# Expert numbers for TensorE: four packed into a word and loaded ahead of the tile loop, in place of a reload of sixteen registers every sixteen tiles

**Trace summary.** The page is one execution under the profiler, slowest core; times in us unless marked ns, Lnnn a source line. Parts: engine busy times, 40 slices in busy tenths (PEclk is TensorE's granted clock), DMA queues, the critical chain, the costliest instruction groups (busy, mean ns, idle before and its releaser), DMA issues.

```text
span 781.2 us, 14111 instructions
## 1 busy us (share of the span) xinstructions
PE 600.9 (77%) x4045; PEld 480.6 (62%) x4045; DVE 511.7 (65%) x1554; ACT 356.5 (46%) x1010; POOL 376.5 (48%) x526
## 2 busy tenths in 40 slices
PE   1579999999789888789986684681689898898930
PEld 1578777877567677678754452570567676676810
DVE  1647767778887667875668436671367684555787
ACT  1013556566746456635687454420234353443510
POOL 6687654654534778623372025332145453444550
PEclk9999999999989999889998675596799998989975
DMA  8999999999999433101343924952344343434669
GB/s 292 237 352 350 349 349 347 344 341 323 333 342 328 129 114 115 37 27 36 92 142 116 396 93 142 328 183 77 110 130 130 110 144 115 151 102 130 189 236 297
DMA packets 135674, 159.37 MB, mean 204 GB/s; under 512 B 15184, under 2 KB 124880, under 8 KB 135344
## 3 DMA queue, kind: packets, MB, share of 16 engines
q1 hardware_dynamic: 113312, 113.90, 47.7%
q10 hardware_dynamic: 14656, 23.20, 8.4%
q0 software_dynamic: 7632, 21.37, 7.5%
HBM read 54.73 MB, written 104.24 MB: 203 GB/s over the span
## 4 chain that ended last, share of the span: by engine, by line
PE 31%; SPq 29%; DMA 14%; issue 10%; DVE 8%; POOL 4%; ACT 3%; ACTq 0%; DVEq 0%; POOLq 0%
SPq L1347 26%; PE ps L605 8%; PE pS L577 5%; DMA stage<-xn_rows 3%; DMA expert_rows<-stage,ixl 3%; DMA expert_rows<-stage 3%; PE pc L556 2%; POOL y_rows L1320 2%; DMA stage<-in_pad 2%; DMA y_rows<-tk,work 2%; SPq L1330 2%; DVE xs L1040 2%; PE ps L522 2%; PE pS L536 2%; DMA work<-y_rows 1%
## 5 line engine op out<-in xcount | busy, mean ns | idle before, releaser
L1320 POOL DMA_INDIRECT y_rows<-tk,work x95 | 96.8, 1019 | 112.4 <-ACT tk L1228 95.0
L556 PE MATMUL pc<-arena,tk 128*128 128x128 f32 x768 | 104.3, 289 | 16.7 <-DVE arena L773 9.6
L556 PEld LDWEIGHTS pc<-arena,tk 128*128 128x128 f32 x768 | 97.6, 203 | 19.8 <-DVE arena L773 13.3
L605 PE MATMUL ps<-arena,work 128*128 x380 | 104.6, 400 | 0.2 <-ACT work L1223 0.2
L1296 POOL TENSOR_TENSOR arena<-arena 128x512 f32<-128x512 f32 x64 | 89.8, 1420 | 11.1 <-ACT arena L1101 11.0
L1310 POOL DMA_INDIRECT expert_rows<-stage,ixl x64 | 63.9, 998 | 59.0 <-DMA stage<-xn_rows 41.8
L577 PE MATMUL pS<-arena,tk 128*128 x190 | 64.9, 425 | 20.9 <-issue 18.5
L1166 ACT ACTIVATE work<-pS,work 128x128 f32<-128x128 f32 x256 | 72.8, 373 | 11.0 <-DVE work L791 10.5
L972 DVE TENSOR_SCALAR work<-ps 128x256 f32<-128x256 f32 x95 | 40.2, 423 | 54.3 <-PE ps L605 51.5
L605 PEld LDWEIGHTS ps<-arena,work 128*128 128x128 f32 x380 | 69.3, 203 | 6.7 <-issue 0.6
L1218 ACT ACTIVATE tk<-work 128x128 f32<-128x128 f32 x95 | 29.4, 310 | 84.0 <-DVE work L972 67.2
(11 more groups left out here) (273 smaller groups left out, 1411.0 us busy)
## 6 DMA issues: line engine op xcount, KB each, us to landing
expert_rows<-stage SPq DMA_DIRECT2D x32, 2176.0 KB, 20.7
work<-expert_rows SPq DMA_DIRECT2D x95, 130.0 KB
arena<-in_w ACTq DMA_DIRECT2D x8, 1536.0 KB, 13.3
stage<-xn_rows SPq DMA_DIRECT2D x64, 136.0 KB
xn_rows<-xnD ACTq DMA_DIRECT2D x16, 512.0 KB
work<-y_rows SPq DMA_DIRECT2D x16, 512.0 KB, 5.1
tk<-in_tk SPq DMA_DIRECT2D x1, 2048.0 KB, 9.4
out<-xs SPq DMA_DIRECT2D x16, 128.0 KB, 2.8
```

Of the source, the lines that this page charges most:

```text
L556: i = pe.matmul(pv, tk[:, h, 128 * d:128 * d + 128], kvv[:, ci, :, :].rearrange("p b (i h j) -> p (b i) h j", i=8, h=8)[:, :, hl, :], star ...
L605: i = pe.matmul(p[U * k:U * k + U, 0:256], xgT[n % 3][:, 128 * c + U * k:128 * c + U * k + U], arena[:, 256 * c:][:, bass.ds(e, 256)], sta ...
L1320: pool.indirect_dma_start(out=Yr, out_offset=bass.IndirectOffsetOnAxis(ap=xg[n % NX][:, 256:257].bitcast(U32), axis=0), in_=y[n % 4], in_o ...
```

**Timings so far.**

| what | us |
|---|---|
| median of 3 runs | 776.68 |
| lowest and highest run | 773.65, 780.56 |
| time of the profiled execution | 783.03 |
| its span, first to last instruction | 781.2 |
| TensorE matmul busy in the span | 600.9 |
| VectorE busy | 511.7 |
| ScalarE busy | 356.5 |
| GpSimd busy | 376.5 |

**Task.**

```python
def _clamped_swiglu(x, wg, wu, wd):
    g = jnp.clip(x @ wg.T, -ALPHA, ALPHA)
    u = jnp.clip(x @ wu.T, -ALPHA, ALPHA)
    return jax.nn.silu(g) * u @ wd.T
...
logits = flat @ router_w.T
scores = jnp.sqrt(jax.nn.softplus(logits))
_, idx = jax.lax.top_k(scores + expert_bias, K)
topv = jnp.take_along_axis(scores, idx, axis=1)
topv = topv / (topv.sum(axis=-1, keepdims=True) + 1e-20)
probs = jnp.zeros((T, E), flat.dtype).at[jnp.arange(T)[:, None], idx].set(topv)
def body(acc, xs):
    wg, wu, wd, p = xs
    return (acc + p[:, None] * _clamped_swiglu(flat, wg, wu, wd), None)
out, _ = jax.lax.scan(body, jnp.zeros_like(flat), (gate_w, up_w, down_w, probs.T))
out = out + _clamped_swiglu(flat, shared_gate_w, shared_up_w, shared_down_w)
```

**Modification.** TensorE's table holds plain expert numbers (0 to 31) in place of multiples of 768, padded to 96 entries. VectorE folds the 96 entries into 24 words (NW) of four five-bit fields with three operations on one row. TensorE loads the 24 words in two loads of twelve registers, ahead of its tile loop and ahead of the wait for the blocks' sums; in each turn of the loop it shifts a word, masks it and multiplies the field by 768. The table for SyncE, and SyncE's own reloads, stay (the table is padded to 96 entries).

```diff
--- before.py
+++ after.py
@@ -51,6 +51,7 @@
 DUMP = 512
 NX = 12
 WR = 16
+NW = -(-NT // 4)
 
 
 def at(t, first, every, n):
@@ -220,7 +221,7 @@
         key = sb("key", [128, NB, 8])
         ixl = sb("ixl", [128, NB, KT], U32)
         pk4 = sb("pk4", [128, NB, KT])
-        regs = sb("regs", [1, 2 * Q * NT], I32)
+        regs = sb("regs", [1, 5 * NW], I32)
         stage = sb("stage", [128, 4, ROW])
 
         carve = cutter(tk[:, 6:8, :].rearrange("p a b -> p (a b)"))
@@ -229,6 +230,7 @@
         step = carve([128, NE])
         eq = carve([128, 2, Q])
         rw_ = carve([128, 2, Q])
+        ecol = carve([128, 4 * NW])
         tq = carve([128, 4, 4])
         tx = carve([128, 4, NE])
         shw = tk[:, 2:5, :].rearrange("p a b -> p (a b)")
@@ -495,7 +497,7 @@
                     pe.wait_ge(*free)
                     pe.wait_ge(s_rw, 1)
                     for k in range(Q):
-                        i = pe.transpose(p[0:1, NT * k:NT * k + NT], rw_[0:NT, m, k:k + 1], ident[0:NT, 0:NT])
+                        i = pe.transpose(p[0:1, 0:4 * NW], rw_[0:4 * NW, m, k:k + 1], ident[0:4 * NW, 0:4 * NW])
                     i.then_inc(s_rwP, 1)
                 for m in at(t, T_PE["pv"], 32, 4 * NB):
                     b, g = m // 4, m % 4
@@ -557,17 +559,17 @@
                                           start=(m == 0), stop=(m == len(parts) - 1))
                     i.then_inc(s_conv, 1)
 
-            breg = [[pe.alloc_register(f"base{i}_{j}") for j in range(WR)] for i in range(2)]
+            word = [pe.alloc_register(f"base{j}") for j in range(NW)]
             base = {}
             pe.wait_ge(s_regs, 2)
+            for i in range(0, NW, 12):
+                pe.load(word[i:i + 12], regs[0:1, 4 * NW + i:4 * NW + i + 12])
+            word = [pe.snap(r, min_val=0, max_val=NE ** 4 - 1) for r in word]
             pe.wait_ge(s_acc, NB)
             for t in range(NT + 6):
-                if Q * t % WR == 0 and t < NT:
-                    w = min(WR, Q * (NT - t))
-                    half = breg[Q * t // WR % 2]
-                    pe.load(half[:w], regs[0:1, Q * (NT + t):Q * (NT + t) + w])
-                    for j in range(w // Q):
-                        base[t + j] = [pe.snap(half[Q * j + k], min_val=0, max_val=768 * (NE - 1)) for k in range(Q)]
+                if t < NT:
+                    field = (word[t % NW] >> 5 * (t // NW)) & 31
+                    base[t] = [pe.snap(field * 768, min_val=0, max_val=768 * (NE - 1))]
                 for n in at(t, 5, 1, NT):
                     p = ybanks[n % 2]
                     if n >= 2:
@@ -935,7 +937,7 @@
                 for _ in at(t, T_DVE["td"], 1, 1):
                     dve.wait_ge(*own.now())
                     dve.tensor_reduce(eq[:, 0, :], cmd_, AX.X, ALU.add).then_inc(*own.up())
-                    dve.tensor_scalar(rw_[:, 1, :], eq[:, 1, :], 768.0, 768.0 * (NE - 1), ALU.mult, ALU.min)
+                    dve.tensor_scalar(rw_[:, 1, :], eq[:, 1, :], 1.0, NE - 1.0, ALU.mult, ALU.min)
                     dve.wait_ge(*own.now())
                     dve.scalar_tensor_tensor(out=eq[:, 0, :], in0=P("unit"), scalar=float(U), in1=eq[:, 0, :],
                                              op0=ALU.mult, op1=ALU.add).then_inc(*own.up())
@@ -950,9 +952,22 @@
                     dve.scalar_tensor_tensor(out=rw_[:, 0, :], in0=eq[:, 1, :], scalar=-512.0, in1=eq[:, 0, :],
                                              op0=ALU.mult, op1=ALU.add).then_inc(s_rw, 1)
                 for m in at(t, T_DVE["te"], 1, 2):
+                    p = place["regs", m]
                     dve.wait_ge(s_rwP, m + 1)
-                    dve.tensor_copy(regs[0:1, Q * NT * m:Q * NT * m + Q * NT].rearrange("o (t q) -> o q t", q=Q),
-                                    place["regs", m][0:1, 0:Q * NT].rearrange("o (q t) -> o q t", q=Q)).then_inc(s_regs, 1)
+                    if m == 0:
+                        dve.tensor_copy(regs[0:1, 0:4 * NW], p[0:1, 0:4 * NW]).then_inc(s_regs, 1)
+                    else:
+                        dve.tensor_copy(ecol[0:1, :], p[0:1, 0:4 * NW]).then_inc(*own.up())
+                        dve.wait_ge(*own.now())
+                        for k in range(2, -1, -1):
+                            o = regs[0:1, 4 * NW:5 * NW] if k == 0 else ecol[0:1, NW * k:NW * k + NW]
+                            i = dve.scalar_tensor_tensor(out=o, in0=ecol[0:1, NW * (k + 1):NW * (k + 2)], scalar=float(NE),
+                                                         in1=ecol[0:1, NW * k:NW * k + NW], op0=ALU.mult, op1=ALU.add)
+                            if k:
+                                i.then_inc(*own.up())
+                                dve.wait_ge(*own.now())
+                            else:
+                                i.then_inc(s_regs, 1)
 
             key4 = key[:, :, 0:KT]
             for t in range(NT + 6):
```

**Effect.** Faster: a run takes 3.0% less time than it did.

The kernel took 753.32 us (median of four runs, 752.54 to 754.35), against 776.3 us before (median of four, 773.65 to 780.56): a ratio of 0.970, 95% interval 0.9654 to 0.9745, 23.0 us less. The profiled execution took 753.16 us, its span is 751.3 us. The profiled execution of before, at 783.03 us, lay 6.7 us over the median of its runs, so the two traces differ by more than the two kernels do.

The account below looks back on a forecast made before the run. The prediction took TensorE to set the pace of the expert loop, from 553 to 750 us. Its sum was 776.7 us, less 31 for five reloads, plus about 5 coming back: 751 us, range 742 to 767 us.

Parts of the forecast that it names:

- TensorE's five waits in the loop lie on the path, and go: TensorE's expert loop: five register reloads stand as waits of up to 3.6 us, 17.1 us in all; the change removes them.
- the price is a register's, 3.4 us for sixteen: TensorE's new loads ahead of the loop: 24 registers at the old rate take about 5.1 us, hidden in 22.8 us.
- a reload costs 6.2 us, five 31 us, because slow tiles follow each wait: Expert loop: sixteen tiles between reloads take 32.86 us, against 26.7 us at 1.67 us each; removing five saves 31 us.
- about 5 us come back, from the new operations on registers and from lost pauses: Expert loop: TensorE's shift, mask and multiplication add 0 to 14 us; pauses lost to scatters and gathers some 2 to 4.
- The way to slower, 806 us: Expert loop: three unhidden operations per tile at 0.21 us each return 61 us against 31 saved; slower by over 1%: 0.05.

**Why the prediction was right, and where its steps missed.**

**The outcome and its main cause.** 751 us was predicted (742 to 767), 753.32 us was measured, 23.0 us less than before. The gain is that TensorE no longer stands still in its tile loop while it loads registers, and the waits were so long because the old table of weights' places began at column 95 of its buffer (a column is one 4-byte word). A load of sixteen registers from there took 4.1 to 4.5 us on TensorE's queue (a dear load); from column 96 it took 1.3 to 1.6 us (a cheap one). With the old kernel's table moved from column 95 to 96, and no packing, the time was 754.28 us: nearly all of the gain. (This kernel also masks four values on SyncE behind the loop; with the same mask and the table at column 98 it took 778.64 us, so the mask is not the cause.) With the packed kernel made to reload sixteen registers every sixteen tiles it was 754.43 us when the words stood at column 96, and 777.15 us when they stood at column 99.

**That TensorE's five waits in the loop lie on the path, and go.** Right. They summed to 17.1 us before, and none of them is left after. Put back at their old length (17.2 us, five waits), they brought back the old time, with a ratio to before of 1.0008 (0.9981 to 1.0035).

**That the price is a register's, 3.4 us for sixteen.** This step was read off the wait alone and was wrong as a rule. It held for the old table: 0.27 us a register in loads of sixteen, 0.28 us in loads of eight. It did not hold for the new one: the two loads of twelve ahead of the loop, forecast at about 5.1 us together, took 0.86 and 1.04 us. The forecast did not suffer, since both lengths hide in the more than 20 us in which TensorE waits for the first gather; two loads of twelve from columns 99 and 111, 6.3 us together, hid there too. But it kept the prediction from seeing that the table's place was the cause. The hint stood in the trace of before: SyncE loaded sixteen registers from the same buffer in 1.17 us.

The Trainium skill, "Runtime: NRT & Kernel Launch", section "Instruction fetch mechanics", puts a TENSOR_LOAD that fills registers from HBM at about 200 ns a register even in bulk. The table here lies in SBUF, and for it the measurement decides: by the medians of loads of sixteen, about 270 ns a register from columns 95, 98 and 99, and 69 to 90 ns from column 96 on. The Trainium skill, "SBUF — State Buffer", section "Specifications (TRN2)", gives SBUF lines of 16 bytes; that the cheap columns are the multiples of four words fits such a line, but no run here shows that the line is the reason, nor at what address the buffer begins.

What the durations say goes a little further. A load from columns 95, 98 or 99 takes 0.26 to 0.28 us for each register by its median, whether it has eight, twelve or sixteen; a load of sixteen from column 96 on takes 0.28 to 0.36 us for each four (1107 and 1432 ns, divided by four). That would fit a load that fetches four words at a time where it begins at a multiple of four, and single words elsewhere. It is an estimate, and no run tests it.

**That a reload costs 6.2 us, five 31 us, because slow tiles follow each wait.** That slow tiles add to the waits was right; that they follow each wait was not, and the size was too large. The price was read from one stretch of sixteen tiles, 32.86 us (less 16 x 1.67 us that is 6.1 us, not 6.2), and multiplied by five. In the profiled execution of before, two tiles behind each of the five waits ran slowly and took 10.9 us more than at 1.67 us a tile; with the waits of 17.1 us that is 28.0 us, 5.6 us a reload. Two windows of it, behind the wait that ends at 684.02 us (the window, its length, TensorE busy, granted clock, DMA share, GB/s):

```profile
684.50:689.00 4.50, 4.50 (x15) 0.50 0.16 55
691.00:696.00 5.00, 5.00 (x29) 1.00 0.31 105
```

The granted clock is at half, 1.2 GHz, behind the wait of 3.40 us, and at 2.4 GHz later. But that does not follow each wait. In the packed kernel with the reloads put back from column 99, three of five waits of the same length left the clock at 1.00. Two windows of that execution, in such a wait and behind it:

```profile
612.00:615.00 3.00, 0.00 (x0) 1.00 0.42 133
616.00:624.00 8.00, 7.87 (x42) 1.00 0.33 93
```

In that execution slow tiles followed two of the five waits and cost 4.4 us (3.35, 2.68, 2.74 and 2.29 us from tile to tile, less four times 1.67 us), and its loop was 5.7 us shorter than that of the profiled execution of before (184.1 against 189.8 us). In the old kernel with its table at column 98, slow tiles followed three of five. The prediction counted them at every reload, from an execution in which every reload had them and which lay 6.7 us over the median of its runs; the median gained 23.0 us, not 31. The Trainium skill, "TensorE: Matmul & The Clock Gate", section "What's actually happening", tells of a gate that passes half of the clock's pulses when TensorE has not been busy; the windows agree with the two levels (0.50 and 1.00).

**That about 5 us come back, from the new operations on registers and from lost pauses.** Next to nothing did. Behind the change TensorE's queue has operations on registers at its gate and up projections that the trace of before does not have there (nanoseconds, least, median and most):

```profile
L607 PEldq ALU_OP  x166: 32/36/42, 550.9 to 714.1; - x166
```

There are 166, as many as 95 masks and 71 shifts (24 tiles need none); no row shows the multiplication by itself. They take 36 ns each by the median, and a plain tile late in the loop takes 1.67 us as before, so they are hidden. Nor did gathers or scatters fall behind: the loop lost 27.5 us in the two traces, and the waits (17.1 us) and the slow tiles (10.9 us) make 28.0 us, so about 0.5 us came back. So two terms missed in opposite ways, 31 for about 23 and 5 for about 0, and it is luck that the sum came out only 2.3 us off.

**The way to slower, 806 us.** By it the shift, the mask and the multiplication of each tile are not hidden and cost 0.21 us each, as much as a register in the old loads. That did not happen: it took the price of a load from column 95 for that of an operation on a register, which is 36 ns, and these were hidden.

**What to carry to other kernels.**

Look at the loads of registers in the trace, line by line and queue by queue, before packing or reordering anything: here two queues that loaded as many registers from one buffer in 1.2 and 4.3 us pointed to the start address, and one column of padding was worth 23 us. Begin each table that a queue loads into registers, and each step within it, at a multiple of four 4-byte words (that four are enough rests on one load of twelve, from word 108; the other cheap loads began at multiples of sixteen). Keep the loads out of the loop where they fit, since behind another wait even dear ones cost nothing that the runs show. And do not count a drop of TensorE's clock behind every short wait from one execution: behind waits of 3.1 to 3.7 us it came in five of five, two of five and three of five cases in three executions, and behind ten waits of at most 1.3 us in none.

**What the runs showed of the hardware.**

- A load of sixteen registers on TensorE's queue takes 1.1 to 1.6 us from column 96 and steps of sixteen from it, and 4.1 to 4.6 us from columns 95, 98 and 99 and steps of sixteen from the first two. Twelve take 0.86 to 1.04 us from columns 96 and 108, against 3.06 to 3.22 us from 99 and 111; eight from 95 and steps of eight take 1.9 to 2.5 us. An even column (98) is as dear as an odd one.
- Of a dear load of 4.3 us about 3.4 us is seen as a wait of TensorE; the rest passes behind matmuls already queued. A load of 1.1 us stood in the loop at a cost of 1.1 us for five (754.43 against 753.32 us), within the spread of the runs.
- The kernels with the dear loads of sixteen spread over 6 to 8 us from run to run (775.15 to 781.5 us in ten runs with the reload from column 99), those without over 1.8 to 4.2 us, in four runs each. That slow tiles follow some waits and not others, as the traces show, would give such a spread; which waits they follow stays open.
